# Two quantized separable convolutions: the depthwise step on 16 diagonal 32x32 tiles of the array instead of four-row, two-column groups of 32 channels

### What does this kernel compute?

```python
def fake_quant(x, bits):
    qmax = float(2 ** (bits - 1) - 1)
    scale = jnp.maximum(jnp.max(jnp.abs(x)) / qmax, 1e-08)      # over the whole tensor
    return jnp.clip(jnp.round(x / scale), -qmax - 1.0, qmax) * scale

def qconv(x, w, b, groups, pad):
    y = conv(fake_quant(x, 8), fake_quant(w, 4), groups=groups, pad=pad)
    return y + b[None, :, None, None]

# x: (8, 128, 192, 192) float32; w1, w2: 3x3 depthwise; p1, p2: 128x128 pointwise
y = qconv(x, w1, b1, groups=128, pad=1)
y = relu(qconv(y, p1, pb1, groups=1, pad=0))
y = qconv(y, w2, b2, groups=128, pad=1)
y = qconv(y, p2, pb2, groups=1, pad=0)
return relu(y) + x
```

### What was edited?

- Channels stay on their 128 partitions. The depthwise step no longer regroups: for 8 rows of one image it issues, for each of 9 taps, 16 matmuls of 32x32 diagonal weights, one for each pair of a row group i (32 channels) and a column group j (2 of the 8 rows). That is 144 matmuls of 384 columns in a step and 192 steps in each of passes 2 and 4.
- The whole padded image (194 rows of 194) lies in SBUF, so the ring image with its edge copies is gone, as is ScalarE's spreading in pass 2.
- Codes are int16 whose bits are read as float16 (offset by 128 where they can be negative), so the casts to bfloat16 are gone. VectorE writes the codes of x straight into the image.
- Evictions take a whole step (4 banks, 128x1536) in one instruction. In pass 2 the conv alternates between banks 0 to 3 and 4 to 7; in pass 4 the pointwise has banks 0 to 3, the conv 4 to 7, and each conv waits until the eviction before it has emptied them.
- Statistics are taken once for 4 steps on 128x6144; the first pass ends with image 0 and leaves its last loads for pass 2.

```diff
-            def depthwise(v, g, img, pos, dst):
...
-                    for dp in range(2):
-                        slot = pos % RING + p0 + dp
-                        for dv in range(2):
-                            last = nc.tensor.matmul(o, quad_mat[:, v, g, dp, dv, kinds[dp], :],
-                                                    img[g][:, slot:slot + count, dv:dv + V],
-                                                    start=(dp + dv == 0), stop=(dp + dv == 2))
+            def depthwise(v, k, bank):
+
+                for tap in range(9):
+                    for j in range(NT):
+                        for i in range(NT):
+                            dst = psum[j * QUAD:(j + 1) * QUAD, bank + i, 0:TE].rearrange("p (r w) -> p r w", w=W)
+                            last = nc.tensor.matmul(dst, diag[i * QUAD:(i + 1) * QUAD, v, tap, :],
+                                                    tap_rows(i, k * SR + 2 * j, tap),
+                                                    start=(tap == 0), stop=(tap == 8))
                 return last
...
+            with pe.Fori(0, NB) as i:
+                for k in range(NSTEP):
+                    pe.wait_ge(p2_quant, NQ * i + min(NQ, (k + 1) // 2 + 1))
+                    pe.wait_ge(p2_evac, NSTEP * i + (k - 1 + HEAD2_EVAC))
+                    pe.sem_inc(conv_begun, 1)
+                    depthwise(CONV1, k, 4 * (k % 2)).then_inc(p2_conv, 1)
...
+            def conv4(i, k):
+                pe.wait_ge(p4_relu, NSTEP * i + (min(k + 2, NSTEP) + HEAD4_RELU))
+                pe.wait_ge(p4_evac, NSTEP * i + (k + HEAD4_EVAC))
+                pe.sem_inc(conv_begun, 1)
+                depthwise(CONV2, k, 4).then_inc(p4_conv, 1)
...
+            def pe_step4(i, k, first=False):
+                if k % SPC == 0:
+                    pe.wait_ge(p4_quant, NCH * i + (k // SPC + 1))
+                pe.wait_ge(p4_relu, NSTEP * i + (k + HEAD4_RELU))
+                pointwise(0, k, 0).then_inc(p4_pw, 1)
+                if k >= LAG4:
+                    conv4(i, k - LAG4)
...
+            def evac(i, k, bank, conv, stored, counted, evacuated):
...
+                act.wait_ge(conv, NSTEP * i + (k + 1))
+                dst = stage[c % 3].rearrange("p (g t n) -> p g t n", g=NT, t=SPC)[:, :, t, :]
+                nc.scalar.activation(dst, psum[:, bank:bank + NT, 0:TE], ACT.Copy, scale=BITS_ONE).then_inc(evacuated, 1)
...
+            def act_step4(i, k, first=False):
+                relu4(i, k)
+                if k >= LAG4:
+                    evac(i, k - LAG4, 4, p4_conv, p4_stored, p4_stats, p4_evac)
...
+            def quant2(i, q):
...
+                nc.vector.tensor_scalar(rows_int[:, 1 + q * XR:1 + (q + 1) * XR, 0:W],
+                                        xring[q % 4].rearrange("p (r w) -> p r w", w=W), ainv[:, 0:1], OFFSET,
+                                        ALU.mult, ALU.add).then_inc(p2_quant, 1)
...
+                nc.vector.tensor_tensor(acc[0], acc[0], stage[c % 3], ALU.max)
+                nc.vector.tensor_tensor(acc[1], acc[1], stage[c % 3], ALU.min).then_inc(counted, 1)
...
-                nc.vector.tensor_copy(ycode3[c % 2], yint[c % 3]).then_inc(p3_codes, 1)
...
-                    nc.vector.tensor_copy(out_codes[c % 2], slot).then_inc(codes, 1)
```

More of the change, by code:

```diff
@@ L157, in separable_convs @@
[L157 to L168, removed]
@@ L170, in separable_convs @@
-        psum = ctx.enter_context(nc.psum_tensor("psum", [P, 8, 512], F32))
[L172 to L176, removed]
+        xring = [view(k * XW, XW, F32) for k in range(4)]
+        IMG_AT = 4 * XW
+        img_words = IMG // 2
+        img_int = view(IMG_AT, img_words, I16)
+        img_f16 = view(IMG_AT, img_words, F16)
+        rows_int = img_int[:, FRONT:FRONT + SLOTS * PITCH].rearrange("p (r w) -> p r w", w=PITCH)
@@ new lines, in separable_convs @@
+        STAGE_AT = IMG_AT + img_words
+        stage = [view(STAGE_AT + k * YW, YW, I16) for k in range(3)]
+        ACC_AT = STAGE_AT + 3 * YW
+        acc = [view(ACC_AT + k * YW, YW, I16) for k in range(2)]
+        assert ACC_AT + 2 * YW <= ARENA
+        yring = [view(k * YW, YW, I16) for k in range(3)]
+        ycode = [view(k * YW, YW, F16) for k in range(3)]
+        pw_diff = [view(3 * YW + k * WE, WE, F32) for k in range(2)]
+        xring5 = [view(at, XW, F32) for at in [3 * YW] + [IMG_AT + k * XW for k in range(5)]]
@@ L179, in separable_convs, with tap_rows @@
+        assert IMG_AT + 5 * XW <= STAGE_AT
+        yout = [view(STAGE_AT + k * XW, XW, F32) for k in range(4)]
+        psum = ctx.enter_context(nc.psum_tensor("psum", [P, 8, 512], F32))
+        def tap_rows(i, row, tap):
+            kh, kw = divmod(tap, 3)
+            at = FRONT + (row + kh) * PITCH + kw - 1
+            two = img_f16[i * QUAD:(i + 1) * QUAD, at:at + 2 * PITCH]
+            return two.rearrange("p (r w) -> p r w", w=PITCH)[:, :, 0:W]
         used = [0]
@@ L190, in separable_convs @@
         ascale, ainv = cols(4), cols(4)
[L191 to L199, removed]
+        comb, requant = cols(4), cols(4)
+        dw_shift = cols(1)
+        pw_shift = cols(2)
+        dwq_shift = cols(NT)
+        rbias1, rbias2, rbias3, rscale2, oscale, obias = (cols(1) for _ in range(6))
+        cand = cols(2 * NT)
+        ytop = cols(1)
         params_in = sem("params_in")
         dve_chain = sem("dve_chain")
-        pool_chain = sem("pool_chain")
         w_part = sem("w_part")
@@ L246, in separable_convs @@
         p4_stats = sem("p4_stats")
[L247 removed]
+        p4_stored = [sem(f"p4_stored{k}") for k in range(3)]
         p5_in = [sem(f"p5_in{k}") for k in range(3)]
@@ L300, in _ @@
[L300 to L314, removed]
-                sp.wait_ge(evac, 2 * NSTEP * i + (2 * t + 2 + head_evac))
-                for wp in range(2):
-                    for r in range(2):
-                        j = 2 * wp + r
-                        dst = ints[i, (g - 1) * QC:(g + 1) * QC, r, c * CE + wp * SE:c * CE + (wp + 1) * SE]
-                        sp.dma_start(dst.rearrange("(g c) n -> c g n", g=2),
-                                     pairs[pair][j * QC:(j + 1) * QC]).then_inc(stored[pair], 16)
@@ new lines, in _, with load2 @@
+            with sp.Fori(2, NB) as i:
+                for q in range(NQ):
+                    sp.wait_ge(p1_reduced, NQ * i + (q - 3 - NQ))
+                    load_x(xring[q % 4], i, q).then_inc(p1_in[q % 4], 16)
+            for m in range(NQ):
+                sp.wait_ge(p1_reduced, NX - NQ + m - 3)
+                load_x(xring[m % 4], 0, (m + 4) % NQ).then_inc(p1_in[m % 4], 16)
+            def load2(i, q):
+                sp.wait_ge(p2_quant, NQ * i + (q - 3))
+                load_x(xring[q % 4], i, q).then_inc(p2_in[q % 4], 16)
@@ new lines, in store, with chunk2 @@
+            def store(i, c, ints, stored, evac, head_evac):
+                sp.wait_ge(evac, NSTEP * i + (SPC * c + SPC + head_evac))
+                for j in range(NT):
+                    dst = ints[i, :, c, j, :].rearrange("(g c) n -> c g n", g=NT)
+                    src = stage[c % 3][j * QUAD:(j + 1) * QUAD, :].rearrange("p (g n) -> p g n", g=NT)
+                    sp.dma_start(dst, src).then_inc(stored[c % 3], 16)
+            def chunk2(i, c, last=False):
+                for q in (2 * c + 4, 2 * c + 5):
+                    if q < NQ:
+                        load2(i, q)
+                    elif not last:
+                        load2(i + 1, q - NQ)
+                store(i, c, ints1, p2_stored, p2_evac, HEAD2_EVAC)
@@ L348, in _, with load_y @@
+            with sp.Fori(0, NB - 1) as i:
+                for c in range(NCH):
+                    chunk2(i, c)
+            for c in range(NCH):
+                chunk2(NB - 1, c, last=True)
+            def load_y(ints, arrived, i, c):
+                sp.dma_start(yring[c % 3], ints[i, :, c].rearrange("c j n -> c (j n)")).then_inc(arrived[c % 3], 16)
+            sp.wait_ge(p2_quant, NX)
+            for k in range(3):
+                sp.wait_ge(p2_stored[k], 64 * (NC // 3))
             for c in range(3):
-                load_ints1(yint, p3_in, 0, c)
@@ L421, in _, with chunk4 @@
-            for c in range(NCH):
-                loads5(0, c)
-            with sp.Fori(1, NB) as i:
-                for c in range(NCH):
-                    loads5(i, c)
+                    sp.wait_ge(p3_pw, 2 * NW * i + 2 * NWC * (c - 2))
+                    load_y(ints1, p3_in, i, c)
+            def load4(i, c):
+                sp.wait_ge(p4_pw, NSTEP * i + SPC * (c - 2))
+                load_y(ints1, p4_in, i, c)
+            def chunk4(i, c, last=False):
+                if c + 3 < NCH:
+                    load4(i, c + 3)
+                elif not last:
+                    load4(i + 1, c + 3 - NCH)
+                store(i, c, ints2, p4_stored, p4_evac, HEAD4_EVAC)
@@ new lines, in _, with load5 @@
+            for c in range(3):
+                sp.wait_ge(p3_pw, 2 * NWC * (NC - 2 + c))
```

(245 more changed lines are left out.)

797 lines of the change are left out of this document (183 added, 614 removed).

### Where does the old version spend its time?

The page is one execution under the profiler, slowest core; times in us unless marked ns, Lnnn a source line. Parts: engine busy times, 40 slices in busy tenths (PEclk is TensorE's granted clock), DMA queues, the critical chain, the costliest instruction groups (busy, mean ns, idle before and its releaser), DMA issues.

```text
span 2996.1 us, 43359 instructions
## 1 busy us (share of the span) xinstructions
PE 1851.1 (62%) x14266; PEld 874.2 (29%) x14306; DVE 2297.6 (77%) x2267; ACT 1794.6 (60%) x1587; POOL 124.1 (4%) x113
## 2 busy tenths in 40 slices
PE   0000099999999967666899999999522333223332
PEld 0000045544454432222355555555200000000000
DVE  8999978887888889999677877777855555555555
ACT  0000078877787759998798999999533333333333
POOL 6800000000000010000000000000000000000000
PEclk9999999999999989999899999999755555555555
DMA  9999989998998956665676767767899999999999
GB/s 401 430 430 430 430 305 330 324 310 308 331 312 309 312 171 252 252 252 219 245 223 214 232 217 225 232 216 225 305 429 429 428 429 429 429 429 429 429 429 412
DMA packets 159327, 984.36 MB, mean 329 GB/s; under 512 B 21744, under 2 KB 23920, under 8 KB 110064
## 3 DMA queue, kind: packets, MB, share of 16 engines
q1 hardware_dynamic: 144240, 831.71, 74.9%
q10 hardware_dynamic: 14976, 151.00, 11.8%
HBM read 680.64 MB, written 301.99 MB: 328 GB/s over the span
## 4 chain that ended last, share of the span: by engine, by line
issue 53%; DMA 33%; DVE 9%; ACT 2%; PE 2%; SPq 1%; DVEq 0%; ACTq 0%; POOL 0%; POOLq 0%
DMA arena<-ints 23%; DMA arena<-x 10%; DVE arena L789 3%; DVE arena L687 2%; DVE col L549 2%; ACT arena L875 2%; DVE arena L746 1%; PE psum L1079 1%; PE psum L1080 1%; DVE arena L679 0%; SPq L366 0%; DVE ymax L695 0%; ACT arena L869 0%; ACT arena L937 0%; PE psum L1084 0%
## 5 line engine op out<-in xcount | busy, mean ns | idle before, releaser
L995 PE MATMUL psum<-arena,quad_mat 128*128 128x384 bf16 (+5 forms) x6528 | 1088.0, 320 | 4.9 <-issue 4.9
L995 PEld LDWEIGHTS psum<-arena,quad_mat 128*128 128x128 bf16 x6528 | 591.6, 98 | 495.5 <-issue 145.1
L825 ACT ACTIVATE arena<-psum 128x768 int16<-128x768 f32 x768 | 619.9, 807 | 154.9 <-PE psum L995 154.3
L937 ACT ACTIVATE arena<-psum,pwb,col 128x1536 f32<-128x1536 f32 x192 | 320.1, 1722 | 543.9 <-DVE arena L789 309.3
L1009 PE MATMUL psum<-arena,pw_mat 128*128 128x256 bf16 (+1 forms) x752 | 265.3, 505 | 597.7 <-ACT arena L937 575.2
L841 ACT ACTIVATE arena<-psum 128x1568 bf16<-128x1568 f32 x192 | 283.6, 1477 | 409.2 <-PE psum L1023 398.8
L746 DVE TENSOR_SCALAR arena<-arena,col 128x3072 int16<-128x3072 int16 x192 | 202.3, 1076 | 359.9 <-DMA arena<-ints 359.7
L597 DVE TENSOR_TENSOR arena<-arena 128x1536 int16<-128x1536 int16 x376 | 359.3, 956 | 80.6 <-ACT arena L825 78.4
L1023 PE MATMUL psum<-arena,ident 128*32 128x384 bf16 x3072 | 172.1, 344 | 386.1 <-DVE arena L577 359.7
L598 DVE TENSOR_TENSOR arena<-arena 128x1536 int16<-128x1536 int16 x376 | 357.8, 952 | 0.0
L549 DVE TENSOR_REDUCE col<-arena 128x1 f32<-128x3072 f32 x96 | 321.5, 3353 | 24.4 <-DMA arena<-x 23.1
(11 more groups left out here) (62 smaller groups left out, 872.3 us busy)
## 6 DMA issues: line engine op xcount, KB each, us to landing
arena<-x SPq DMA_DIRECT2D x280, 1536.0 KB, 18.4
arena<-ints SPq DMA_DIRECT2D x144, 1536.0 KB, 7.8
ints<-arena SPq DMA_DIRECT2D x768, 192.0 KB, 3.3
out<-arena ACTq DMA_DIRECT2D x88, 1536.0 KB, 11.2
arena<-x SPq DMA_DIRECT2D x8, 1344.0 KB, 22.2
out<-arena ACTq DMA_DIRECT2D x8, 1344.0 KB, 10.0
arena<-x SPq DMA_DIRECT2D x8, 192.0 KB, 22.4
out<-arena ACTq DMA_DIRECT2D x8, 192.0 KB, 13.6
```

Source lines behind the costliest of these rows:

```text
L825: nc.scalar.activation(stage[t % 8][:, hh * 2 * PAIR:(hh + 1) * 2 * PAIR].rearrange("p (k n) -> p k n", n=PAIR), psum[:, 4 + 2 * hh:6 + 2 ...
L937: nc.scalar.activation(yout[q % 4].rearrange("p (j r v w) -> p r w j v", r=2, v=V, w=2)[:, r], psum_step(NBANK * (s % 2)).rearrange("p k n ...
L995: last = nc.tensor.matmul(o, quad_mat[:, v, g, dp, dv, kinds[dp], :], img[g][:, slot:slot + count, dv:dv + V], start=(dp + dv == 0), stop= ...
```

### How fast was the old version?

| what | before |
|---|---|
| median of 3 runs | 2993.33 us (2993.09 to 2994.8) |
| the profiled execution | 2997.89 us, span 2996.1 us |
| PE busy, matmuls | 1851.1 us (62%), 14266 |
| PE weight loads | 874.2 us (29%), 14306 |
| VectorE busy | 2297.6 us (77%) |
| ScalarE busy | 1794.6 us (60%) |
| HBM traffic | 680.64 MB read, 301.99 MB written, mean 328 GB/s |

### Faster or slower?

New time over old: 1.284, so slower.

The changed kernel takes 3844.57 us (median of 4 runs, 3833.17 to 3850.74) against 2993.66 us (median of 4 runs of the kernel before): a ratio of 1.284, 95% interval 1.281 to 1.287, so it is 28% slower.

| pass | before | after | difference |
|---|---|---|---|
| 1, maximum of x | 371 | 370 | -1 |
| 2, depthwise 1 | 752 | 1137 | +385 |
| 3, pointwise 1, maximum | 306 | 267 | -39 |
| 4, pointwise 1, depthwise 2 | 710 | 1216 | +506 |
| 5, pointwise 2, output | 857 | 858 | +1 |

A forecast was written before the change was run, and what follows sets the result against it. After the change, VectorE was to bound pass 2 and alternating conv and eviction pass 4. The terms: 2993 - 140 (pass 2) - 90 (pass 3) + 75 (pass 4) = 2838 us; predicted 2840 us, range 2690 to 3500.

The forecast's parts named there:

- The failed step: Depthwise conv in passes 2 and 4: 16 ns per small matmul, 144 a step, so 2.3 us a conv, 192 times.
- The way to the other side: Conv: load and matmul pairs overlap poorly; 28 ns each gives about 3380 us, 56 ns near 4900 us; chance of slower 0.43.
- The alternation in pass 4: Pass 4: conv and eviction share four banks and must alternate, 4.27 us a step, 820 us in all, +75 us.
- Pass 2's floor: Pass 2: VectorE becomes the bound, 367 us of running extremes plus 174 us for codes, about 560 us, -140 us.
- Pass 3: Pass 3, bound by VectorE for 361 of 380 us: without its casts about 290 us, -90 us.
- Passes 1 and 5: Passes 1 and 5: they move data at 430 GB/s and keep their bytes, so no change was forecast.
- the three windows taken for passes 2 to 4: Passes 2, 3 and 4 of the kernel before: taken as 700, 380 and 745 us long, the base for the savings.

### Why was the prediction wrong?

**The main cause.** TensorE was starved of instructions. The depthwise step became 144 matmuls with 144 weight loads, so the unrolled loop bodies of passes 2 and 4 grew from 1,657 and 1,689 to 6,974 and 7,163 instructions. They come from memory again for each image: 468 packets of 256 instructions instead of 90, in pass 2 on average 4.8 us apart, while the 128 pairs of a packet run in 1.7 to 3.0 us. The conv waited 940 us in all for nothing else that the trace shows ("issue"). Fetching again is not by itself the loss: the kernel before fetched its body of 1,657 instructions again for each image too, but in its pass 2 a packet came only once in 11 us on average, and TensorE waited for "issue" for 23 of 752 us. With the same matmuls, loads and transfers in a loop body of about 1,200 instructions (the moving data read from a fixed strip, so that the addresses repeat) the kernel took 2858 us with 16 packets; in bodies of about 7,000, 3878 us with 468. That difference of 1020 us is larger than the whole loss of 851 us.

**The failed step: a conv of 2.3 us, 192 times in each of the two passes.** The prediction took the price of a small pair of load and matmul from busy times in the trace before, where column tiles cost 56 ns and their loads 20.8 ns, chose 16 ns for sixteen tiles, and multiplied. As a price on the array this was right: 15.5 ns a pair where instructions were there (432 in 6.69 us). The sum lacked a term: what it takes to bring the pair's two instructions. In pass 2, 1106 us of conv over 27,648 pairs are 40 ns each, of which TensorE was busy for 20; with the loop body of about 1,200 instructions it was busy for 15 ns a pair in that pass. Pass 2 took 1137 us where 560 were forecast, pass 4 1216 us where 820 were.

**The way to the other side** was named with a wrong mechanism. It had pairs of 28 ns, or 56 ns at worst, because tiles might not overlap; 28 ns would have made 3380 us, and the time came out at 3845 us, above the range. The tiles did overlap. Halving the columns of every depthwise matmul left 3862 us, so neither streaming nor overlap set the time. Nor did the clock, granted at 0.66 in pass 2's conv after the change: with half the columns it was 1.00 there, and pass 2 took 1160 us against 1137.

**The alternation in pass 4** (2.3 us of conv, 1.72 of eviction, 0.25 of handing over, 820 us in all) was a sound term that other waits covered. With the short loop bodies pass 4 took 731 us, 3.8 us a step; the eviction to int16 took 1.45 us, less than the 1.72 taken from a row with a float32 output.

**Pass 2's floor** of 560 us by VectorE was near but of the wrong engine: with the short loop bodies it took 630 us, DMA busy for 0.95 of it, at 357 GB/s. **Pass 3** was forecast to save 90 us without its casts and saved 39, from 306 to 267 us. The 90 were read from a window of 380 us, of which the first 73 us still belonged to pass 2; VectorE's busy time in the pass fell from 299 to 241 us. **Passes 1 and 5** stayed within 2 us, as said.

So, apart from the missing term, the sum of 2838 us was close to what the short loop bodies showed, 2858 us, but that is partly luck. Against that run, pass 2 was forecast 70 us too short, passes 3 and 4 23 and 89 us too long, and the three windows taken for passes 2 to 4 were together 57 us longer than the passes, so that passes 1 and 5 had as much too little. The sizes differed in both directions and nearly cancelled. The design loses its gain, and 851 us more, to the wait for its instructions; a kernel with short loop bodies that reads the image itself was not run.

**What the Trainium skill says.** The Trainium skill, in "Runtime: NRT & Kernel Launch", section "Instruction fetch mechanics", says that TensorE's buffer of 2,048 instructions is refilled in blocks of 256 ahead of execution, and that crossing a block is mostly hidden. The blocks agree with this trace (7.67 MB in 468 packets), and the size is consistent with loop bodies of 1,196 instructions staying and of 2,326 not. It leaves open why, in the kernel before, pass 2's body of 1,657 was fetched again for each image, while pass 4's of 1,689 showed no packet after its first three images. "Mostly hidden" holds for the kernel before (23 us in its pass 2) and not for the changed one: TensorE stood 940 us for "issue", at the ends of packets.

**How much is traffic.** With pass 2's loads of x cut to a sixteenth, pass 2 fell from 1137 to 993 us. In the changed kernel's pass 2 the packets came 3.4 us apart on average where the data moved less than 50 GB/s meanwhile, and 5.9 us where it moved over 300. Even at 3.4 us, an estimate: the 229 packets of the conv's window are about 770 us, and with the 31 us to the next pass about 800 us, more than the 752 us of the kernel before. By this estimate traffic made the loss of pass 2 larger; the fetching alone had already taken the gain. That pass 4, with less traffic (127 GB/s), has packets 5.0 us apart is not explained by this and stays open.

### What carries over to other kernels?

Before splitting a matmul into tiles, count the instructions of TensorE's loop body and how long each works: here a pair on a 32x32 tile ran in 15.5 ns, while its two instructions arrived at 26 ns a pair where little else moved (3.36 us over 128) and 38 ns on average (4.8 us over 128). A gap that the trace puts down to "issue", in stretches of 126 to 128 pairs, with one packet on the instruction queue for each, is this wait; the test is to run the same work from a loop body short enough to stay (1,196 instructions did, 2,326 did not; where the limit lies between them was not looked for). Unrolling to avoid register arithmetic, or fixed addresses over a whole image, has this price once the body is long and each instruction short: the long matmuls of the kernel before hid the same fetching.

### What did the runs show of the hardware that I had not expected?

- The time from one packet to the next in pass 2: 3.4 us on average with less than 50 GB/s moving, 5.3 to 5.9 us beside 100 GB/s or more, though a packet's own transfer lasts 1.0 us. What fills the rest is not shown.
- A loop body that doesn't stay pays in full: with 8 steps (2,326 and 2,389 instructions) the kernel took 3973 us, more than with 24 steps (3878 us).
- Sixteen 32x32 tiles do run together: at best 128 matmuls of 384 columns with 128 weight loads in 1.69 us, 13 ns each, against 56 ns of busy time for a column tile in the kernel before.
- TensorE's granted clock and the time did not go together: it was 0.99 in pass 2 before and 0.66 in its conv after, where TensorE was busy for 561 of 1106 us; with half the columns TensorE was busy for only 404 of 1129 us and the clock was 1.00, yet the kernel took as long.
